# One row's input loaded by eight indirect transfers from GpSimd in place of one transfer from SyncE

## Chip, cores and metric

The kernel runs on 1 core of a Trainium2 chip (8 cores on two dies). The metric is the device time of one execution in microseconds (us).

## What is computed

A transformer block over 4 batch rows of 1024 tokens with 256 channels, all float32. The reference, cut:

```python
xn = _layernorm(x)                       # x: (4, 1024, 256)
# attention: 16 heads of 16 channels, causal
q, k, v = (split_heads(xn @ W.T + b) for W, b in ((Wq, bq), (Wk, bk), (Wv, bv)))
q, k = rope(q), rope(k)
att = softmax(where(tril, q @ k.T / sqrt(16), -inf))
attn = (att @ v) @ Wo.T + bo
# feed-forward: 16 blocks of 64 hidden units, the router keeps 4 per token
mask = top_4(softmax(xn @ router_w.T + router_b))
h = relu(where(mask, xn @ w1.T + b1, 0))
ffn = where(mask, h, 0) @ w2.T + b2
out = x + attn + ffn
```

## The kernel before, in words

**Batch rows, tiles, groups.** "Row" in the kernel's title means a batch row b (0 to 3). Its 1024 tokens are NT = 8 tiles of 128 tokens; `x_sb` holds one batch row's input as 128 partitions x 8 tiles x 256 channels, so one tile of it is 128x256 (128 KB) and the whole is 1 MB. The 16 heads are worked on in 4 groups of 4 heads, so there are 16 groups n over the whole run, and group n belongs to batch row n // 4. There is one `x_sb`: batch row b + 1 is normalised in it, and transposed from it into `xnT`, while batch row b is computed.

**Order of work.** Every engine runs a list of instructions in order. The lists are written once, by a planner (`arrange`) that keeps estimated times of the engines and puts one thing after another into the order of the matrix engine (TensorE, PE); ScalarE (ACT) and VectorE (DVE) follow that order, and GpSimd (POOL) has a list of its own, `POOL_ORDER`, filled by the same planner. Nothing is reordered at run time; engines wait for each other by semaphores.

**Softmax maxima.** For each group the row maxima are found first by PE and VectorE (lines 1190, 1471 to 1482). When half of the queries of a group have them, POOL splits the maxima into three bf16 pieces (`split_maxima`, lines 935 to 944, five small instructions that wait for each other). PE then turns these pieces with one matmul (line 1199, step "maxT"; it waits on `max_pcs`, which the last instruction of the split raises), VectorE copies the result to `max_pcT` (line 1499), and SyncE (SP) places it through memory as extra rows of `q_st` (`place_maxima`, lines 744 and 746), where the scores of that group (line 1253) read them.

**Other work of POOL.** The rotation of queries and keys of the next batch row ("sin", "cos", "add": lines 880 to 885) and their cut into bf16 pieces ("high", "rest", "mid", "low": lines 899 to 908), the normalisation of the next input (line 923, one instruction for each of 8 tiles), gates of the hidden units (line 916) and biases (line 950). `POOL_ORDER` has, around the change: split of group 1, half 1; "sin" and "cos" of projection 0 of batch row 1; **split of group 2, half 0**; "add" to "low" of projection 0; all steps of projection 1; split of group 2, half 1.

**Loads of the input.** SP issues all transfers, one after the other on one queue, and waits for semaphores in that order. `load_x(b)` waits until ScalarE has taken the last transposes of batch row b - 1 out of `x_sb`, and then loads batch row b:

```python
def load_x(b):
    sp.wait_ge(s_out, S_COUNT["xnT", b - 1, NT // 2 - 1])
    sp.dma_start(x_sb[:], x_rows[b]).then_inc(x_in, 16)
```

For batch row 2 it stands in SP's order after the first placing of maxima of group 1 and before the second (`place_maxima(1, 1)`). VectorE computes mean and variance from `x_sb` later (`ln_stats`, line 1360), waiting on `x_in`.

Of the kernel before, what the change touches and what calls it, by code (L numbers as in the profile page):

```python
# [9 lines left out]
I32 = mybir.dt.int32  # L10
# [4 lines left out]
P = 128  # L15
B, T, D = 4, 1024, 256
H, HD = 16, 16
F, NBLK, TOPK = 1024, 16, 4
NT = T // P
# [491 lines left out]
S_COUNT = {what: n + 1 for n, what in enumerate(S_ORDER)}  # L511
# [4 lines left out]
def block_kernel(nc, x, wqT, bq, wkT, bk, wvT, bv, woT, bo, rwT, rb, w1T, b1, w2T, b2,  # L516
                 cos_c, sin_c, ident_c, identb_c, tri_c, late_tri_c, sel_c, wo_last_c, term_scratch, max_scratch, y_scratch, gate_scratch, out):
    with ExitStack() as ctx:
        def sb(name, shape, dt=F32):
            return ctx.enter_context(nc.sbuf_tensor(name, shape, dt))  # L520

        def sem(name):
            return ctx.enter_context(nc.semaphore(name))
# [4 lines left out]
        x_sb = sb("x_sb", [P, NT, D])  # L528
        xnT = sb("xnT", [P, 2, KB, T])
# [51 lines left out]
        guess = sb("guess", [P, NT], I32)  # L581
        square = sb("square", [P, NT])
        warm = sb("warm", [P, 2])

        x_in = sem("x_in")
        x_pair_in = [sem(f"x_pair_in{u}") for u in range(NT // 2 - 1)]
# [14 lines left out]
        s_out = sem("s_out")  # L601
# [27 lines left out]
        y_out = [sem("y_out0"), sem("y_out1")]  # L629
        y_in = [sem("y_in0"), sem("y_in1")]  # L630
        stored = [sem("stored0"), sem("stored1")]

        x_rows = x.rearrange("(b t p) d -> b p t d", p=P, t=NT)
        out_rows = out.rearrange("(b t p) d -> b p t d", p=P, t=NT)
# [8 lines left out]
        def _(sp):  # L643
            for u in range(NT // 2):
                t = slice(2 * u, 2 * u + 2)
# [35 lines left out]
# [5 lines that stand above are left out]
            def store_out(b, h):  # L686

                sp.wait_ge(m_out, M_COUNT["out", b, 2 * h + 1])
                t = slice(h * NT // 2, (h + 1) * NT // 2)
                sp.dma_start(out_rows[b, :, t, :], acc[:, t, :]).then_inc(stored[h], 16)  # L690
# [24 lines left out]
            def store_pieces(b, r):  # L715

                for piece, done in enumerate((high_done, mid_done, low_done)):
                    sp.wait_ge(done, chain(b, r))
                    for t in range(NTERM):
                        if (Q_PIECE, K_PIECE)[r % 2][t] == piece:  # L720
                            sp.dma_start(term_rows(b, r, t), pieces[:, r % 2, piece, :]).then_inc(
                                pieces_out[r // 2], 16)
# [14 lines left out]
            def place_maxima(n, half):  # L737

                if n >= GROUPS:
                    return  # L740
                sp.wait_ge(m_out, M_COUNT["maxT", n, half])
                if n:
                    sp.wait_ge(max_rows[half], n * 16)
                sp.dma_start(max_scratch[half], max_pcT[:, half, :]).then_inc(max_out[half], 16)
                sp.wait_ge(max_out[half], (n + 1) * 16)
                sp.dma_start(q_st[KROWS:SROWS, n % STACKS, :, half * HALF:(half + 1) * HALF],
                             max_scratch[half].rearrange("(k c i) m -> k c (i m)", k=NPIECE, c=GH)).then_inc(
                                 max_rows[half], 16)
# [54 lines left out]
            for b in range(B):  # L803
                n = b * NG
                more = b + 1 < B
                place_maxima(n, 1)
                if b == 0:
                    store_pieces(0, 3)
                load_stacks(n + 2)
                if b:  # L810
                    store_chosen(b)
                    store_y(n - 1, 1)
                    load_y(b - 1, 1, 2, 4)
                    load_gates(b, 0)
                    load_gates(b, 1)
                store_y(n, 0)
                place_maxima(n + 1, 0)
                if b:
                    store_out(b - 1, 0)
                    load_acc(b, 0)  # L820
                    store_out(b - 1, 1)
                    load_acc(b, 1)
                if b + 2 < B:
                    load_x(b + 2)
                elif not more:
                    sp.wait_ge(s_out, S_COUNT["xnT", B - 1, NT // 2 - 1])
                    sp.dma_start(x_sb[:, 0:2, :], wo_last_c).then_inc(wo_last_in, 16)

                place_maxima(n + 1, 1)
                if b:  # L830
                    load_gates(b, 2)
                store_y(n, 1)
                load_stacks(n + 3)
                if more:
                    store_pieces(b + 1, 0)
                store_y(n + 1, 0)
                place_maxima(n + 2, 0)
                if more:
                    store_pieces(b + 1, 1)

                place_maxima(n + 2, 1)
                if b:
                    load_gates(b, 3)
                store_y(n + 1, 1)
                if more:
                    load_stacks(n + 4)
                store_y(n + 2, 0)
                place_maxima(n + 3, 0)
                if more:
                    store_pieces(b + 1, 2)  # L850

                place_maxima(n + 3, 1)
                store_y(n + 2, 1)
                if more:
                    load_stacks(n + 5)
                    store_pieces(b + 1, 3)
                store_y(n + 3, 0)
                load_y(b, 0, 0, 2)
                load_y(b, 1, 0, 2)
                load_y(b, 0, 2, 4)  # L860
                if more:
                    place_maxima(n + 4, 0)
                else:
                    load_y(b, 1, 2, 3)
                    load_y(b, 1, 2, 3, P // 2)
# [8 lines left out]
        def _(pool):  # L874
# [51 lines left out]
            def split_maxima(n, half):  # L926

                if n == 0 and half == 0:
                    pool.wait_ge(pad_set, 6)
                pool.wait_ge(m_out, M_COUNT["max", n, ((NU if half else 4) - 1) * GH])  # L930
                if n:
                    pool.wait_ge(m_out, M_COUNT["maxT", n - 1, half])
                top = row_max[:, n % 2, half].rearrange("p h i -> p (h i)")
                done = 4 * SPLITS[n, half]
                nc.gpsimd.tensor_scalar(max_neg[:], top, -1.0, None, ALU.mult).then_inc(max_step, 1)  # L935
                pool.wait_ge(max_step, done + 1)
                high, mid, low = (max_pc[:, half, k * GH * 4:(k + 1) * GH * 4] for k in range(NPIECE))
                nc.gpsimd.tensor_copy(high, max_neg[:]).then_inc(max_step, 1)
                pool.wait_ge(max_step, done + 2)
                nc.gpsimd.tensor_tensor(max_rest[:], max_neg[:], high, ALU.subtract).then_inc(max_step, 1)  # L940
                pool.wait_ge(max_step, done + 3)
                nc.gpsimd.tensor_copy(mid, max_rest[:]).then_inc(max_step, 1)
                pool.wait_ge(max_step, done + 4)
                nc.gpsimd.tensor_tensor(low, max_rest[:], mid, ALU.subtract).then_inc(max_pcs, 1)

            def add_biases(b, h):

                t = slice(h * NT // 2, (h + 1) * NT // 2)
                pool.wait_ge(acc_in[h], b * 16 + 16)
                nc.gpsimd.tensor_tensor(acc[:, t, :], acc[:, t, :], bo_sb[:, None, :].broadcast_to([P, NT // 2, D]),  # L950
                                        ALU.add).then_inc(acc_ready[h], 1)

            nc.gpsimd.memset(chosenT[:], 0.0).then_inc(ones_set, 1)
            nc.gpsimd.memset(v_sb[:, :, :, :, HD:VW], 1.0).then_inc(ones_set, 1)
            pool.wait_ge(xn_ready, NT)
# [15 lines left out]
            for what in POOL_ORDER:  # L971
                if what[0] == "gate":
                    gate(*what[1:])
                elif what[0] == "split":
                    split_maxima(*what[1:])
                elif what[0] == "xn":
                    normalise_x(*what[1:])
                elif what[0] == "bias":
                    add_biases(*what[1:])
                elif what[0] in CHAIN[0:3]:  # L980
                    rotate(*what)
                else:
                    split(*what)
# [347 lines left out]
        def _(dve):  # L1331
# [20 lines left out]
            def ln_stats(b, *tiles):  # L1352

                for t in tiles:
                    if b == 0 and t % 2 == 0:
                        dve.wait_ge((*x_pair_in, x_in)[t // 2], 16)
                    elif b and t == 0:
                        dve.wait_ge(x_in, b * 16 + 16)
                    ln_steps[0] += 1
                    nc.vector.bn_stats(stats[:, t, :], x_sb[:, t, :]).then_inc(ln_step, 1)  # L1360

# [318 lines left out]
```

## Time and profile before

| | |
|---|---|
| time, median of 2 runs | 801.88 us (800.85 and 802.90) |
| span of the profiled execution | 801.0 us (first to last instruction; no other time of that execution is listed) |
| PE busy | 784.9 us, 98% of the span |
| VectorE, ScalarE, POOL busy | 603.6, 409.4, 336.4 us |
| transfers | 88.59 MB, mean 111 GB/s; 87.70 MB of it on SP's queue |

Times in a profile are microseconds from the first instruction of the span unless marked ns. A line such as "159.91 0.25 POOL L935 ... [4.75 <-DVE row_max L1474]" gives the start, the duration, the engine, the source line, the operation, and in brackets how long the engine had been idle before and which instruction let it go. PEld is the weight load of PE, which runs beside its matmuls; SPq is SP's transfer queue. The granted clock (PEclk) is TensorE's clock as a share of 2.4 GHz.

### The profile page before, as it was taken

What the parts mean: (1) busy time and instruction counts of PE and PEld (TensorE: products, weight loads), DVE (VectorE), ACT (ScalarE), POOL (GpSimd) and SP (SyncE); (2) the same over time, 40 slices, a digit from 0 to 9 for tenths busy, and PEclk for the clock granted to TensorE, in tenths of its full rate; (3) what the DMA queues carried; (4) which work ended last, traced back from release to release, by engine and by line L of the source; (5) the groups of instructions that cost most, each with busy time, mean ns of one, the idle gap of its engine ahead of it and who ended that gap; (6) DMA issues with size and microseconds to landing.
All of it is one profiled execution on the core that took longest, in us unless ns stands there. A gap on an engine that the chain in (4) does not pass through costs nothing.

```text
span 801.0 us, 14032 instructions
## 1 busy us (share of the span) xinstructions
PE 784.9 (98%) x4987; PEld 472.6 (59%) x4987; DVE 603.6 (75%) x1641; ACT 409.4 (51%) x862; POOL 336.4 (42%) x347
## 2 busy tenths in 40 slices
PE   8999989999999999999999999999999999999998
PEld 3677545544545566555756655665666646565675
DVE  6868968888998778587796878669586778869413
ACT  4523444756465455446373654646365445646462
POOL 4495056766241169458234227818702013112120
PEclk9999999999999999999999999999999999999999
DMA  8962523433243636242161634424060464210021
GB/s 263 283 179 80 158 69 89 177 76 112 79 148 97 160 112 179 81 134 81 29 194 37 151 99 123 169 70 141 5 201 25 102 153 108 66 42 15 3 79 54
DMA packets 66357, 88.59 MB, mean 111 GB/s; under 512 B 7360, under 2 KB 34880, under 8 KB 66288
## 3 DMA queue, kind: packets, MB, share of 16 engines
q1 hardware_dynamic: 66288, 87.70, 37.5%
q8 instruction: 39, 0.64, 0.3%
q14 instruction: 30, 0.25, 0.1%
HBM read 49.71 MB, written 37.98 MB: 109 GB/s over the span
## 4 chain that ended last, share of the span: by engine, by line
PE 89%; DVE 5%; issue 2%; POOL 1%; ACT 1%; DMA 1%; SPq 0%; DVEq 0%; ACTq 0%; POOLq 0%
PE o_bank L1271 16%; PE banks L1190 14%; PE banks L1253 14%; PE banks L1176 14%; PE banks L1160 13%; PE banks L1134 7%; PE banks L1143 3%; PE banks L1219 3%; PE banks L1257 2%; POOL x_sb L923 1%; DVE part_max L1479 1%; DVE banks L1482 1%; ACT probs L1057 1%; PE banks L1124 1%; DVE row_max L1471 1%
## 5 line engine op out<-in xcount | busy, mean ns | idle before, releaser
L1057 ACT ACTIVATE probs<-banks 128x512 f32<-128x512 f32 (+1 forms) x608 | 309.0, 585 | 289.1 <-PE banks L1257 136.2
L1253 PE MATMUL banks<-q_st,k_st 99*128 99x512 bf16 (+3 forms) x768 | 208.8, 327 | 2.9 <-DVE row_max L1482 0.7
L1190 PE MATMUL banks<-k_st,q_st 96*128 96x512 bf16 (+3 forms) x768 | 208.6, 327 | 1.1 <-DVE row_max L1474 0.4
L1479 DVE TENSOR_REDUCE part_max<-banks 128x1 f32<-128x512 f32 x256 | 159.4, 677 | 6.8 <-PE banks L1190 6.2
L1482 DVE CUSTOM_DVE_ANT_0 banks<-banks,tri,part_max 128x512 f32<-128x512 f32 (+2 forms) x192 | 108.7, 622 | 51.4 <-PE banks L1190 50.9
L1271 PE MATMUL o_bank<-probs,v_sb 128*17 128x512 f32 (+3 forms) x1536 | 133.2, 487 | 0.0
L1160 PE MATMUL banks<-xnT,w_sb 128*128 128x256 f32 x512 | 131.5, 383 | 0.5 <-DVE row_max L1471 0.5
L1482 DVE CUSTOM_DVE_ANT_0 banks<-banks,tri 128x512 f32<-128x512 f32 (+2 forms) x192 | 102.0, 578 | 28.9 <-PE banks L1190 28.8
L1176 PE MATMUL banks<-w_sb,hT 128*128 128x256 f32 x512 | 121.7, 382 | 0.0
L1253 PEld LDWEIGHTS banks<-q_st,k_st 99*128 99x128 bf16 x768 | 70.5, 97 | 73.1 <-ACT probs L1057 16.6
L1190 PEld LDWEIGHTS banks<-k_st,q_st 96*128 96x128 bf16 x768 | 69.0, 98 | 68.8 <-issue 19.5
L916 POOL TENSOR_TENSOR hT<-hT,gates 128x512 f32<-128x512 f32 x48 | 55.3, 1157 | 126.8 <-ACT hT L1043 99.4
L1160 PEld LDWEIGHTS banks<-xnT,w_sb 128*128 128x128 f32 x512 | 92.7, 189 | 20.7 <-DVE row_max L1471 1.0
L1176 PEld LDWEIGHTS banks<-w_sb,hT 128*128 128x128 f32 x512 | 94.6, 190 | 16.2 <-DVE row_max L1474 0.5
L935 POOL TENSOR_SCALAR max_neg<-row_max 128x16 f32<-128x16 f32 x32 | 8.1, 253 | 212.9 <-DVE row_max L1471 136.5
L1271 PEld LDWEIGHTS o_bank<-probs,v_sb 128*17 128x17 f32 x1536 | 40.1, 97 | 85.2 <-issue 62.4
L1043 ACT ACTIVATE hT<-banks,b_sb 128x256 f32<-128x256 f32 x128 | 60.3, 474 | 47.8 <-PE banks L1165 27.5
L1257 PE MATMUL banks<-identb,tri 128*128 128x128 bf16 (+1 forms) x320 | 73.6, 230 | 0.0
L1482 DVE DVE_READ_ACCUMULATOR2_ANT row_max<- 128x1 f32 x384 | 53.8, 140 | 0.0
L880 POOL TENSOR_TENSOR rope_sb<-rope_sb,sin_sb 128x1024 f32<-128x1024 f32 x14 | 32.9, 2349 | 28.6 <-DVE rope_sb L1404 28.6
L1517 DVE STREAM_TRANSPOSE o_bank<-o_bank 128x512 f32<-128x512 f32 x31 | 22.6, 728 | 27.6 <-PE o_bank L1271 27.5
L923 POOL TENSOR_SCALAR x_sb<-x_sb,mv,rstd 128x256 f32<-128x256 f32 x24 | 29.0, 1222 | 32.7 <-DVE rstd L1383 32.7
(106 smaller groups left out, 788.4 us busy)
## 6 DMA issues: line engine op xcount, KB each, us to landing
term_scratch<-pieces SPq DMA_DIRECT2D x84, 256.0 KB, 3.1
q_st<-term_scratch SPq DMA_DIRECT2D x16, 768.0 KB, 6.0
k_st<-term_scratch SPq DMA_DIRECT2D x16, 768.0 KB, 8.4
y_scratch<-o_norm SPq DMA_DIRECT2D x31, 256.0 KB, 2.4
gates<-gate_scratch SPq DMA_DIRECT2D x24, 256.0 KB, 6.3
acc<-in_x SPq DMA_DIRECT2D x8, 512.0 KB, 3.9
rope_sb<-y_scratch SPq DMA_DIRECT2D x15, 256.0 KB
out<-acc SPq DMA_DIRECT2D x7, 512.0 KB, 2.9
```

The costliest lines, as they stand in the source:

```text
L916: nc.gpsimd.tensor_tensor(hT[:, blocks, :], hT[:, blocks, :], gates[:, q % 2, blocks, :], ALU.mult).then_inc(gated, 1)
L1043: nc.scalar.activation(hT[:, m, :], filled("hid", b, q, m)[:, 0:QTR], ACT.Relu, bias=b1_sb[:, m:m + 1]).then_inc(s_out, 1)
L1057: nc.scalar.activation(probs[:, h:h + shared(k), PROBS_AT[u]:PROBS_AT[u] + w], bank, ACT.Exp, scale=SCALE).then_inc(s_out, 1)
L1134: last = nc.tensor.matmul(bank, w[:, k, mb * P:(mb + 1) * P], xnT[:, b % 2, k, c * HALF:(c + 1) * HALF], start=(k == 0), stop=(k == KB - 1))
L1160: last = nc.tensor.matmul(bank[:, 0:QTR], w1_sb[:, k, m * P:(m + 1) * P], xnT[:, b % 2, k, tokens], start=(k == 0), stop=(b > 0 and k == K ...
L1176: last = nc.tensor.matmul(bank[:, 0:D], hT[:, m, t % 2 * P:(t % 2 + 1) * P], w2_sb[:, m, :], start=(m == 0), stop=(m == FB - 1))
L1190: last = nc.tensor.matmul(bank[:, d], q_st[0:KROWS, at, h + d, i * P:(i + 1) * P], k_st[0:KROWS, at, h + d, c * HALF:c * HALF + w], start= ...
L1253: last = nc.tensor.matmul(bank[:, i], k_st[0:SROWS, at, h + i, j * P:(j + 1) * P], q_st[0:SROWS, at, h + i, q0:q0 + w], start=(i == 0), st ...
L1257: last = nc.tensor.matmul(bank[:, :, 0:P], tri_k, identb[:, None, :].broadcast_to([P, shared(k), P]), start=False, stop=True)
L1271: last = nc.tensor.matmul(o_bank[h * OW:h * OW + VW, q0:HALF], v_sb[:, b % 2, j, g * GH + h, :], probs[:, h, PROBS_AT[u]:PROBS_AT[u] + HAL ...
L1479: ins = nc.vector.tensor_reduce(part_max[:, h, at:at + 1], bank[:, 0:w], AX.X, ALU.max)
L1482: ins = nc.vector.tensor_tensor_reduce(bank[:, 0:w], bank[:, 0:w], tri[:, HALF - w:HALF], 1.0, least, ALU.add, ALU.max, to)
```

## The change

For batch row 2 alone, SP no longer issues the transfer. POOL issues eight indirect transfers instead, one for each tile of 128 tokens: each takes the row numbers of its 128 partitions from a table `rows_of`, which POOL fills once at the start (iota: row 2048 + 128 t + p for partition p, tile t). POOL issues them right ahead of the split of group 2, half 0, after the same wait for the transposes of batch row 1. VectorE waits for all eight (semaphore `gathered`, 8 x 16) before the statistics of batch row 2. Batch rows 0, 1 and 3 are loaded as before.

```diff
+        rows_of = sb("rows_of", [P, NT], I32)
...
-                if b + 2 < B:
+                if b + 2 < B and b:
                     load_x(b + 2)
+                elif b + 2 < B:
+                    pass
...
+            def gather_x(b):
+
+                pool.wait_ge(s_out, S_COUNT["xnT", b - 1, NT // 2 - 1])
+                for t in range(NT):
+                    nc.gpsimd.indirect_dma_start(x_sb[:, t, :], None, x,
+                                                 bass.IndirectOffsetOnAxis(ap=rows_of[:, t:t + 1], axis=0)).then_inc(gathered, 16)
...
+            nc.gpsimd.iota(rows_of[:], [[P, NT]], base=2 * T, channel_multiplier=1).then_inc(rows_set, 1)
             nc.gpsimd.memset(chosenT[:], 0.0).then_inc(ones_set, 1)
...
                 elif what[0] == "split":
+                    if what[1:] == (2, 0):
+                        pool.wait_ge(rows_set, 1)
+                        gather_x(2)
                     split_maxima(*what[1:])
...
-                        dve.wait_ge(x_in, b * 16 + 16)
+                        if b == 2:
+                            dve.wait_ge(gathered, NT * 16)
+                        else:
+                            dve.wait_ge(x_in, 16 * (1, 2, 0, 3)[b])
```

## Rows read from the trace of the kernel before

**Rows 1.** The page: busy time by engine, and the chain by engine.
```profile
PE 784.9 (98%) x4987; PEld 472.6 (59%) x4987; DVE 603.6 (75%) x1641; ACT 409.4 (51%) x862; POOL 336.4 (42%) x347
...
PE 89%; DVE 5%; issue 2%; POOL 1%; ACT 1%; DMA 1%; SPq 0%; DVEq 0%; ACTq 0%; POOLq 0%
```

**Rows 2.** Timeline of POOL around the change, 128 to 160 us.
```profile
128.82 2.36 POOL L882 TENSOR_TENSOR rope_sb<-rope_sb,cos_sb 128x1024 f32<-128x1024 f32 x1
131.15 0.26 POOL L935 TENSOR_SCALAR max_neg<-row_max 128x16 f32<-128x16 f32 x1
...
132.32 0.22 POOL L944 TENSOR_TENSOR max_pc<-max_rest,max_pc 128x16 bf16<-128x16 f32 x1
...
153.02 2.14 POOL L908 TENSOR_TENSOR pieces<-rope_sb,pieces 128x1024 bf16<-128x1024 f32 x1
159.91 0.25 POOL L935 TENSOR_SCALAR max_neg<-row_max 128x16 f32<-128x16 f32 x1 [4.75 <-DVE row_max L1474]
```

**Rows 3.** PE's line 1199: two weight loads (timeline) and a piece of the chain.
```profile
136.56 0.10 PEld L1199 LDWEIGHTS banks<-identb,max_pc 128*128 128x128 bf16 x1
...
161.40 0.10 PEld L1199 LDWEIGHTS banks<-identb,max_pc 128*128 128x128 bf16 x1 [0.24 <-POOL max_pc L944]
...
136.94 0.06 PE banks L1199
```

**Rows 4.** Timeline of SP's transfer queue, 113 to 151 us.
```profile
113.86 0.41 SPq L684 DMA_DIRECT2D x_sb<-in_x  x1
122.50 0.33 SPq L744 DMA_DIRECT2D max_scratch<-max_pcT  x1
...
135.97 5.85 SPq L721 DMA_DIRECT2D term_scratch<-pieces  x6
149.76 0.32 SPq L778 DMA_DIRECT2D y_scratch<-o_norm  x1
150.18 0.37 SPq L744 DMA_DIRECT2D max_scratch<-max_pcT  x1
```

**Rows 5.** Waits of SP: total us, times, longest us.
```profile
SPq L684 <- ACT xnT L1016: 16.8, 2, 11.1
```

**Rows 6.** Statistics of row 2's input: count, ns min/median/max, first and last start.
```profile
L1360 DVE BATCH_NORM_STATS2 stats<-x_sb x8: 404/410/420, 204.4 to 217.1; 128x6 f32<-128x256 f32 x8
```

**Rows 7.** Waits of POOL at the start: total us, times, longest us.
```profile
POOL k_st L957 <- DVE x_sb L1395: 10.6, 1, 10.6
```

**Rows 8.** Transfers: 128 KB stores (median landing), 256 KB loads of `x_sb` (min/median/max).
```profile
out<-acc SPq DMA_DIRECT2D x4, 128.0 KB, 1.8
...
L646 SPq DMA_DIRECT2D x_sb<-in_x x4: 434/453/469, 0.7 to 2.7; - x4
...
DMA to landing us min/median/max: 2.8/3.2/4.2
```

**Rows 9.** POOL's instruction over one tile of `x_sb` (ns min/median/max).
```profile
L923 POOL TENSOR_SCALAR x_sb<-x_sb,mv,rstd x24: 1213/1219/1256, 102.6 to 426.8; 128x256 f32<-128x256 f32 x24
```

**Rows 10.** Timelines of ScalarE and VectorE: first work behind line 1199.
```profile
140.50 1.08 ACT L1057 ACTIVATE probs<-banks 128x512 f32<-128x512 f32 x2 [3.62 <-PE banks L1253]
...
139.63 2.48 DVE L1479 TENSOR_REDUCE part_max<-banks 128x1 f32<-128x512 f32 x4 [0.74 <-PE banks L1190]
```

**Rows 11.** Timeline of PE: two waits for POOL, 109 to 113 us.
```profile
109.95 0.66 PE L1124 MATMUL banks<-ident,x_sb 128*128 128x128 f32 x4 [1.38 <-POOL x_sb L923]
...
112.35 0.85 PE L1124 MATMUL banks<-ident,x_sb 128*128 128x128 f32 x4 [1.64 <-POOL x_sb L923]
```

**Rows 12.** Windows: length, busy of PE, PEld, DVE, ACT, POOL; PEclk, DMA, GB/s.
```profile
110.00:112.00 2.00, 0.71 (x5) 0.43 (x5) 0.61 (x4) 0.60 (x1) 2.00 (x2) 1.00 0.00 0
112.00:114.00 2.00, 1.65 (x6) 1.13 (x7) 0.44 (x2) 0.60 (x1) 0.30 (x1) 0.67 0.00 0
114.00:116.00 2.00, 2.00 (x4) 0.82 (x3) 0.11 (x2) 0.00 (x0) 0.00 (x0) 0.50 0.52 100
```

**Rows 13.** Timeline of ScalarE: the next projection's first half.
```profile
162.03 0.69 ACT L1029 ACTIVATE rope_sb<-banks,bqk_sb 128x512 f32<-128x512 f32 x1 [1.22 <-PE banks L1134]
```

More of the change, by code:

```diff
@@ L631, in block_kernel @@
         stored = [sem("stored0"), sem("stored1")]
+        rows_set = sem("rows_set")
+        gathered = sem("gathered")
         x_rows = x.rearrange("(b t p) d -> b p t d", p=P, t=NT)
```

## Prediction

> **What bounds the kernel now.** The page comes first. The matrix engine (PE) is busy for 98% of the span and holds 89% of the chain that ended last [rows 1]. So nothing done on GpSimd (POOL) or SyncE (SP) costs or saves time by itself. It does so only by making PE wait, or by ending a wait of PE. The question is therefore whether some PE instruction stands close behind the place where the change puts new work.
>
> The diff puts it on POOL, ahead of the split of the row maxima of group 2, half 0. I read POOL's timeline there [rows 2]. The reader is to see that POOL has no idle time at that point: the cosine product ends at 128.82 + 2.36 = 131.18 us, the split starts at 131.15 and its last instruction ends at 132.32 + 0.22 = 132.54. The next idle time of POOL is the 4.75 us ahead of the split of half 1, at 159.91; the piece chain before it ends at 153.02 + 2.14 = 155.16.
>
> Then who waits for that split. PE turns the split's result (max_pc) with one matmul on line 1199, and it waits there for max_pcs. PE executes in order, so everything after it waits too. Its weight load starts at 136.56, and the matmul lies on the chain that ended last [rows 3]. From the end of the split to that load there are 136.56 - 132.54 = 4.02 us. This is the cover: any delay of POOL up to 4.0 us is hidden, and any more is PE idle time, microsecond for microsecond, on an engine that has nothing else in its order to do.
>
> **What is removed from SP.** One issue of 0.41 us at 113.86, with the wait ahead of it for the last transposes of row 1 (16.8 us over two such waits, the longest 11.1) [rows 4, 5]. The next thing in SP's order is the store of maxima for group 1, half 1, which waited until 122.50 for its own data [rows 4]. SP thus reaches that wait earlier and waits longer: nothing gained. No one waited for the data either: the first statistics on row 2's input start at 204.4 us [rows 6], 90 us after the transfer was issued. The removed step is worth 0.
>
> **What is added on POOL ahead of the loop.** One iota of 128x8 integers. POOL sat idle for 10.6 us ahead of its third memset, waiting for VectorE [rows 7]; the iota stands before that wait and is covered many times over: 0. If that cover were gone it would cost a small POOL instruction; those of the split take 0.22 to 0.26 us [rows 2].
>
> **What is added ahead of the split.** Two waits and eight indirect transfers.
> - The wait on rows_set is for an instruction of the first microseconds: 0. The wait on the last transposes of row 1 is the one that SP held before, and it let SP go at 113.86 [rows 4], 17 us before POOL gets there: 0.
> - The eight transfers are the unknown. The trace of before has no transfer issued by POOL, so I bound what one keeps POOL busy. From below: SP's issue of the whole megabyte, 0.41 us [rows 4]. From above: POOL is held until each transfer has landed; 128 KB stores landed in 1.8 us and the 256 KB loads into x_sb in 2.8 us at the least [rows 8]. In between lies the nearest row: POOL's own instruction over one such 128x256 tile, 1.22 us, eight of them for a row of the batch [rows 9]. I take 1.22. It is the same engine, the same tile and the same count, and one issue has to handle 128 row numbers, which is more work than SP's plain transfer and less than waiting for a landing. So D = 8 x 1.22 = 9.8 us. The ends are 8 x 0.41 = 3.3 and 8 x 2.8 = 22.4.
> [...]
>
> **The stall.** The split ends D later, at 142.3, and PE's weight load moves from 136.56 to there: 9.8 - 4.0 = 5.7 us of PE idle time. Does anything give it back? Only if ScalarE or VectorE had a backlog to clear during the stall. They had none: ahead of their first work behind this point ScalarE idled 3.62 us and VectorE 0.74, both for PE [rows 10]. So nothing comes back.
>
> **The clock.** PE's granted clock is part of the price. Earlier in the same trace PE waited twice for POOL, 1.38 and 1.64 us, and was busy 0.71 us of 110 to 112; behind that the granted clock stood at 0.67, then 0.50 (the lower of its two levels, 1.2 GHz) and returned [rows 11, 12]. The loss there is (1 - 0.67) x 2 + (1 - 0.50) x 2 = 1.7 us. An idle stretch of 5.7 us is longer, so I add 1.7.
>
> **What stands behind the eight transfers on POOL.** The rest of the rotation of projection 0 and all of projection 1's, with their pieces (up to 155.16), then the split of half 1. All of it moves by D, everything paced by PE moves by 5.7, so relative to its readers it is 4.0 us later. The split of half 1 had 4.75 us of idle time ahead of it [rows 2], so it still starts when its maxima are there, with 0.7 us to spare; PE's line 1199 at 161.40 had waited 0.24 us for it [rows 3], so this is the place that comes next if the first one is mis-sized. SP's piece stores (from 135.97, 5.85 us) end 8 us before the store of values at 149.76 and the placing of maxima at 150.18, which wait for other things [rows 4]; 4.0 of these 8 are used. ScalarE writes the next projection into the buffer of projection 0 at 162.03 [rows 13], 6.9 us after the end of both chains; 4.0 of these are used: covered. The input itself lands by about 144 (131.2 + 9.8 + 2.8) and is needed at 204 [rows 6]: covered.
>
> **Sum.** 5.7 + 1.7 = 7.4 us on the profiled execution, whose span is 801.0 us (no other time of it is shown; the two timed runs are 800.85 and 802.90, so span and run time agree within their scatter). Against the median, 801.88 + 7.4 = 809.3; I say 809, 0.9% more. What a measurement of this kernel can tell from no change is about 2%, here 16 us.
>
> **Rivals.**
> - A, not slower: the issues are hidden. If one keeps POOL for 0.50 us or less, 8 x 0.50 = 4.0 fits the cover and PE never waits: 801.9. For it: SP's issue, 0.41, and SP's short ones of 0.33 to 0.36 [rows 4]. Against it: on POOL even instructions over 16 columns take 0.22 to 0.26 [rows 2], and an issue with 128 addresses is more than one of those.
> - B, slower by about 2%: POOL is held until each transfer lands, 1.8 to 2.8 us each [rows 8]. At 2.3, D = 18.4, the stall 14.4, with the clock 16.1: 818. At 2.8 it is 822. For it: a transfer of 128 separate rows is handled by the engine itself, and nothing here shows that it runs ahead. Against it: SP issues six piece stores in a row, without waiting for landings, in 5.85 us and less [rows 4].
> [...]
> - C, faster: SP, free of its 11.1 us wait, does something earlier. It doesn't, as its next wait ended at 122.50 whatever the queue did before [rows 4]; no row gives it more than 0, so 801.9 at best, and a chance only for what I don't see.
> - D, the change doesn't do what it says: the rows would have to be others, or the transfers be moved. The list is 2048 + 128t + p for partition p and tile t, which is row 2 of the batch in the old layout. No chance worth a number.
>
> **How the numbers follow.** Forecast (0.55 to 1.8 us per transfer: 802.3 to 814): 0.72. A: 0.12. B: 0.15. C: 0.01. The range goes from 801 (A, with the scatter of the two runs) to 818 (the middle of B); above it lies the upper half of B, 0.08 to 0.10, below it C. Slower by over 2% begins at 817.9, which needs 2.25 us per transfer: 0.10. Faster by over 2% has no mechanism: 0.01. Within 2%: 0.89.
>
> **What the profile after would show.** POOL: about 10 us more from the end of the cosine product to the start of the split. Eight transfers on a queue of their own, issued near 131 us, and SP without its 113.86 line. PE: idle ahead of line 1199 near 142, put down to POOL's max_pc; directly behind it a granted clock below 1, for some 3 us; the second line 1199, 25 us later, with no more than tenths of idle time. From there to the end everything shifted by the same amount. The prediction is wrong if the gap on POOL is not near 10 us (then the sum follows from 4.0 us less than that gap), if PE's idle time is less than the gap minus 4.0 (then someone gave it back), or if a second PE wait for POOL shows up at the split of half 1.

## The result, and the profile after

The changed kernel takes 815.7 us (median of 2 runs, 815.67 and 815.73) against 801.88: 1.0159 times as long, 95% interval 1.0134 to 1.0185, or 13.8 us more. The profiled execution has a span of 813.7 us against 801.0. The direction and the place were forecast, but 13.8 us are nearly twice the forecast 7.4. That the time lies in the stated range (801 to 818) is luck in part: the prices that the forecast itself allowed for an issue end at 814, and 815.7 lies between them and the 818 of rival B, up to which the range was drawn.

First the page: PE is as long busy as before (784.7 us), but its share of the chain that ended last fell from 89% to 85% [rows 1], and POOL and "issue" took it.

```profile
PE 784.7 (96%) x4987; PEld 472.2 (58%) x4987; DVE 603.8 (74%) x1641; ACT 409.3 (50%) x862; POOL 344.1 (42%) x356
...
PE 85%; DVE 5%; issue 4%; POOL 3%; ACT 1%; DMA 1%; SPq 0%; POOLq 0%; DVEq 0%; ACTq 0%
```

The timeline of POOL, which answers to rows 2:

```profile
127.29 2.36 POOL L887 TENSOR_TENSOR rope_sb<-rope_sb,cos_sb 128x1024 f32<-128x1024 f32 x1
129.82 1.18 POOL L955 DMA_INDIRECT x_sb<-in_x,rows_of  x1 [0.17 <-issue]
131.30 0.95 POOL L955 DMA_INDIRECT x_sb<-in_x,rows_of  x1 [0.30 <-issue]
...
137.55 0.94 POOL L955 DMA_INDIRECT x_sb<-in_x,rows_of  x1 [0.30 <-issue]
144.72 0.95 POOL L955 DMA_INDIRECT x_sb<-in_x,rows_of  x1 [6.23 <-issue]
145.71 0.29 POOL L940 TENSOR_SCALAR max_neg<-row_max 128x16 f32<-128x16 f32 x1
...
167.61 2.13 POOL L913 TENSOR_TENSOR pieces<-rope_sb,pieces 128x1024 bf16<-128x1024 f32 x1
172.57 0.26 POOL L940 TENSOR_SCALAR max_neg<-row_max 128x16 f32<-128x16 f32 x1 [2.83 <-DVE row_max L1493]
```

The reader is to see three things. Behind a first issue of 1.48 us the next ones follow at 1.25 us from start to start (131.30 to 137.55 is 5 x 1.25). The eighth starts 6.23 us after the end of the seventh, and the profile names no releaser ("issue"). It was not the work of another engine that held POOL: VectorE did nothing from 135.88 to 147.52 us, ScalarE nothing from 135.35 to 153.15. From the end of the cosine product (129.65) to the split (145.71) there are 16.1 us where there were none.

PE and the granted clock, which answer to rows 3 and 12 (timeline, then windows: length, busy PE, PEld, DVE, ACT, POOL, granted clock, DMA share, GB/s):

```profile
147.19 0.29 PE L1215 MATMUL banks<-identb,max_pc 128*128 128x128 bf16 x1 [11.77 <-POOL max_pc L949]
...
174.48 0.22 PE L1215 MATMUL banks<-identb,max_pc 128*128 128x128 bf16 x1
...
138.00:140.00 2.00, 0.00 (x0) 0.00 (x0) 0.00 (x0) 0.00 (x0) 0.50 (x1) 0.57 1.05 246
...
146.00:148.00 2.00, 0.81 (x5) 0.26 (x9) 0.48 (x3) 0.00 (x0) 1.70 (x6) 0.50 0.21 66
148.00:150.00 2.00, 2.00 (x16) 0.52 (x12) 1.03 (x1) 0.00 (x0) 1.94 (x2) 0.50 0.00 0
150.00:152.00 2.00, 2.00 (x21) 0.65 (x14) 0.00 (x0) 0.00 (x0) 1.92 (x2) 0.52 0.29 109
152.00:154.00 2.00, 2.00 (x10) 1.24 (x9) 1.72 (x3) 0.85 (x2) 1.86 (x3) 1.00 0.77 285
```

PE stands idle until the split is done. The granted clock fell from 1.00 to 0.50 during the idle time and stayed there for the first 4.8 us of work behind it: 0.81 x 0.50 + 2 x 0.50 + 2 x 0.48 = 2.4 us of work lost. No other level than these two stands in the thirteen profiled executions here. At 0.50 the next matmul starts 0.21 us behind one of 256 columns in bf16 (execution of before, at 112.99: 1.2 columns per ns), at 1.00 it starts 0.22 us behind one of 512 (this one, from 191.35: 2.3 per ns). The second line 1215 shows no idle time, as forecast.

SP's queue, which answers to rows 4: the line at 113.86 is gone. The piece stores moved with POOL (150.58 against 135.97, 14.6 us later), the store of values and the placing of maxima behind them with PE (12.6 us later).

```profile
131.19 0.37 SPq L738 DMA_DIRECT2D q_st<-term_scratch  x1
131.60 0.59 SPq L738 DMA_DIRECT2D k_st<-term_scratch  x1
150.58 6.07 SPq L724 DMA_DIRECT2D term_scratch<-pieces  x6
162.41 0.32 SPq L781 DMA_DIRECT2D y_scratch<-o_norm  x1
162.82 0.37 SPq L747 DMA_DIRECT2D max_scratch<-max_pcT  x1
```

The two lines 738 are the stack loads: SP brings the pieces of keys and queries for a later group into `k_st` and `q_st`, 768 KB each. They start while the gather is being issued, and the transfer engines are busy with a share of about 1 from 136 to 142 us (1.03 to 1.06). The gather's transfers land late beside them, 6.6 us for the seventh against 2.7 for the eighth, which comes behind them ("to landing" counts from the start of an issue until all of its data has arrived). The lines are the source view of line 955, with ns min/median/max of an issue and then us to landing, for all eight and for the seventh alone:

```profile
L955 POOL DMA_INDIRECT x_sb<-in_x,rows_of x8: 942/946/1181, 129.8 to 144.7; - x8
...
DMA to landing us min/median/max: 2.7/7.0/8.6
...
DMA to landing us min/median/max: 6.6/6.6/6.6
```

The seventh lands at 137.55 + 6.6 = 144.1. Less the pause of 0.30 us that stands ahead of the others, the eighth is let go at 144.72 - 0.30 = 144.4.

**The ledger of the two profiled executions.** The changed kernel reaches the end of the cosine product 1.5 us earlier (129.65 against 131.18): in the execution of before the clock had fallen at 112 to 116 [rows 12], in this one it had not, though PE waited there just as long (timeline of PE, then the windows of rows 12):

```profile
110.11 0.66 PE L1140 MATMUL banks<-ident,x_sb 128*128 128x128 f32 x4 [1.38 <-POOL x_sb L928]
112.52 0.66 PE L1140 MATMUL banks<-ident,x_sb 128*128 128x128 f32 x4 [1.64 <-POOL x_sb L928]
...
112.00:114.00 2.00, 1.49 (x8) 0.99 (x9) 0.55 (x2) 0.60 (x1) 0.46 (x1) 1.00 0.00 0
114.00:116.00 2.00, 2.00 (x16) 1.20 (x15) 0.73 (x3) 0.96 (x3) 0.00 (x0) 1.00 0.00 0
```

PE's weight load for line 1215 starts at 147.19; without the gather it would have been at 136.56 - 1.53 = 135.03 [rows 3], so it is 12.2 us late. That is the gap of 16.1 less the cover of 4.0. From there to the end it takes 813.7 - 147.2 = 666.5 us against 801.0 - 136.6 = 664.4: 2.1 us more, about the 2.4 of the clock. Together -1.5 + 12.2 + 2.1 = 12.8, and the spans differ by 12.7.

The rivals: the last transfer waits for landings whatever the space (T), going round the space once costs a fixed time (F), or seven under way are the limit (C).

### The profile page after: what moved, and what is told of

Same layout as the page of the kernel before. It is cut to its first block, busy times and chain, and to the rows that moved or that the text cites. A ratio compares the mean times of both kernels' runs of the same rounds, so it can differ in the third digit from the quotient of the medians.

```text
span 813.7 us, 14041 instructions
## 1 busy us (share of the span) xinstructions
PE 784.7 (96%) x4987; PEld 472.2 (58%) x4987; DVE 603.8 (74%) x1641; ACT 409.3 (50%) x862; POOL 344.1 (42%) x356
## 4 chain that ended last, share of the span: by engine, by line
PE 85%; DVE 5%; issue 4%; POOL 3%; ACT 1%; DMA 1%; SPq 0%; POOLq 0%; DVEq 0%; ACTq 0%
PE o_bank L1287 16%; PE banks L1206 14%; PE banks L1269 13%; PE banks L1192 13%; PE banks L1176 13%; PE banks L1150 6%; PE banks L1159 3%; PE banks L1235 3%; PE banks L1273 2%; POOL x_sb L928 1%; POOL x_sb L955 1%; DVE part_max L1498 1%; DVE banks L1501 1%; DVE row_max L1490 1%; DVE banks L1488 1%
## 5 line engine op out<-in xcount | busy, mean ns | idle before, releaser
L1287 PE MATMUL o_bank<-probs,v_sb 128*17 128x512 f32 (+3 forms) x1536 | 135.3, 493 | 0.0
```

Of the source, the lines that this page charges most:

```text
L1287: last = nc.tensor.matmul(o_bank[h * OW:h * OW + VW, q0:HALF], v_sb[:, b % 2, j, g * GH + h, :], probs[:, h, PROBS_AT[u]:PROBS_AT[u] + HAL ...
```

## The experiments

Ratios are to the kernel before, run on the same chip beside them (its medians there 803.3, 803.8 and 802.9 us). Kernels stand in the order in which they ran.

**e1_ring72.** More reserved space.

```diff
-dynamic_dma_scratch_size=1024
+dynamic_dma_scratch_size=1152
```

> [...] Theory R (space): the eighth transfer waited 6.2 us because the reserved space holds seven transfers and the eighth has to wait until earlier ones drain; with room for one more all eight issues follow each other at 1.25 us, POOL's gap is 10.0 us instead of 16.2, PE idles 5.5 to 6 us on its line 1215 instead of 11.8, and the time is 809 us (808 to 811). Rival T (the eighth transfer waits for landings, or only seven may be under way, whatever the space): unchanged, 815.7.

Measured: 815.8 us, ratio 1.0160 (1.0120 to 1.0199), and the eighth still waits. POOL's timeline:

```profile
137.40 0.94 POOL L955 DMA_INDIRECT x_sb<-in_x,rows_of  x1 [0.30 <-issue]
144.87 0.94 POOL L955 DMA_INDIRECT x_sb<-in_x,rows_of  x1 [6.53 <-issue]
```

The expectation of R missed; either R is wrong, or 1152 bytes are still too few.

**e2_stacks_later.** The stack loads out of the gather's way.

```diff
-                load_stacks(n + 3)
+                if b:
+                    load_stacks(n + 3)
                 if more:
                     store_pieces(b + 1, 0)
+                if not b:
+                    load_stacks(n + 3)
```

> The changed kernel with the load of the stacks of group 3 (two transfers of 768 KB) moved in SyncE's order behind the stores of the pieces of projection 0, so that the gather has the transfer engines to itself; the reserved space stays at 1024 bytes. Theory R with traffic (the seven transfers stay in the space because the stack loads hold up their draining): the eighth transfer waits under 1 us, PE idles 5.5 to 7 us, 809 to 810 us. Rival F (going round the space once costs a fixed 6 us): the eighth still waits about 6 us, 815 to 816.

Measured: 813.0 us, ratio 1.0129 (1.0091 to 1.0166). The eighth's wait falls from 6.2 to 2.3 us, not under 1, and PE idles 7.9 us, so neither expectation met the size (POOL's timeline, the landing times of these eight and of the seventh alone, and PE's wait):

```profile
137.17 0.94 POOL L958 DMA_INDIRECT x_sb<-in_x,rows_of  x1 [0.30 <-issue]
140.45 0.95 POOL L958 DMA_INDIRECT x_sb<-in_x,rows_of  x1 [2.33 <-issue]
...
DMA to landing us min/median/max: 2.7/2.8/3.5
...
DMA to landing us min/median/max: 2.7/2.7/2.7
...
PE banks L1218 <- POOL max_pc L952: 7.9, 1, 7.9
```

The wait is no fixed 6 us (F falls). The seventh transfer, issued at 137.17, lands 2.7 us later, at 139.9; the eighth is let go by 140.45 - 0.30 = 140.15. So it waits for the landing of the seventh, the last one under way, and the traffic of the stack loads only makes that landing late (6.6 us in the changed kernel, 2.7 here).

**e3_seven.** Seven by POOL, the eighth tile by SP (the loop runs to 7; SP loads `x_sb[:, 7:NT, :]` at the old place).

> Seven indirect transfers on POOL; the eighth tile is loaded by SyncE at the old place. Theory R: no wait, POOL's gap is 8.75 us, PE idles 8.75 - 4.0 = 4.7 us, with 1.7 us of clock 808 us (807 to 809.5). Rival T by landings (the last transfer, whichever it is, waits for the others): about 6 us more, 814 to 815.

Measured: 810.0 us, ratio 1.0079 (1.0050 to 1.0107). No issue waits and PE idles 4.6 us at its line 1216. The last of the seven doesn't wait for landings, so T falls.

**e5_in_idle_time.** All eight on POOL, at other places.

```diff
-                    if what[1:] == (2, 0):
+                    split_maxima(*what[1:])
+                    if what[1:] == (2, 1):
                         pool.wait_ge(rows_set, 1)
-                        gather_x(2)
-                    split_maxima(*what[1:])
+                        gather_x(2, range(4))
...
                 else:
                     split(*what)
+                    if what == ("low", 1, 2):
+                        gather_x(2, range(4, NT))
```

> All eight indirect transfers stay on POOL, but four are issued behind the split of group 2, half 1, and four behind the last piece of projection 2, where POOL idled 5.6 and 7.2 us in the kernel before. Theory: the cost was only that PE's line 1215 stood 4.0 us behind the old place; here 4 x 1.25 = 5.0 us fit the idle time, PE doesn't wait, 801 to 803 us. Rival (transfers of POOL cost something wherever they stand, through the transfer engines or the memory port): 804 us or more.

Measured: 802.9 us, ratio 0.9994 (0.9974 to 1.0014). The 13.8 us are gone with all eight transfers still on POOL. And the eighth waited here too (POOL's timeline, and the landing times of the fourth and of the seventh):

```profile
165.68 0.94 POOL L955 DMA_INDIRECT x_sb<-in_x,rows_of  x1 [0.30 <-issue]
...
181.82 1.03 POOL L955 DMA_INDIRECT x_sb<-in_x,rows_of  x1 [0.15 <-issue]
184.40 0.95 POOL L955 DMA_INDIRECT x_sb<-in_x,rows_of  x1 [0.30 <-issue]
187.97 0.95 POOL L955 DMA_INDIRECT x_sb<-in_x,rows_of  x1 [2.62 <-issue]
...
DMA to landing us min/median/max: 2.7/2.7/2.7
...
DMA to landing us min/median/max: 3.0/3.0/3.0
```

Four of the seven before it had landed by 165.68 + 2.7 = 168.4, 17 us before its wait began, so only three were under way, and it waited all the same, until the seventh (184.40 + 3.0 = 187.4) had landed. A limit on the number under way (C) can't do that; an order in space, whose end the eighth reaches, can.

**e8_three.** Three by POOL at the place of the change, five tiles by SP (the loop runs to 3; SP loads `x_sb[:, 3:NT, :]`).

> Three indirect transfers on POOL at the place of the change, the other five tiles in one transfer of SyncE at the old place. Theory (cover): POOL's gap is 3 x 1.25 + 0.1 = 3.9 us, which is under the 4.0 us between split and PE's line 1199 in the kernel before, so PE doesn't wait for it (at most 0.2 us), and the time is that of the kernel before (ratio 0.997 to 1.003). Rival (each transfer costs PE its 1.25 us, cover or not): 1.005 or more.

Measured: 803.3 us, ratio 0.9996 (0.9977 to 1.0015). The split starts 3.9 us behind the end of the cosine product (128.13 + 2.35 = 130.48), and PE's weight load has no wait ahead of it (timelines of POOL and of PE's weight loads):

```profile
128.13 2.35 POOL L888 TENSOR_TENSOR rope_sb<-rope_sb,cos_sb 128x1024 f32<-128x1024 f32 x1
130.65 1.18 POOL L956 DMA_INDIRECT x_sb<-in_x,rows_of  x1 [0.17 <-issue]
134.38 0.29 POOL L941 TENSOR_SCALAR max_neg<-row_max 128x16 f32<-128x16 f32 x1
...
135.88 0.10 PEld L1216 LDWEIGHTS banks<-identb,max_pc 128*128 128x128 bf16 x1
```

The cover of 4.0 us is real: three transfers cost nothing.

**e9_space768.** Less reserved space.

```diff
-dynamic_dma_scratch_size=1024
+dynamic_dma_scratch_size=768
```

> The changed kernel with the reserved space cut from 1024 to 768 bytes per partition. Theory R (the transfers fill the space in order, and the one that no longer fits waits until all before it have landed): an earlier transfer than the eighth waits, the sixth if the space is used as given, the fourth if it is rounded down; behind the wait the space is free again. The waiting transfer starts after the landing of the one before it, and PE idles 11 to 16 us, 815 to 820 us. Rival C (seven under way are the limit, whatever the space): the eighth alone waits 6 us, as in the changed kernel, ratio 1.016.

Measured: 818.6 us, ratio 1.0186 (1.0146 to 1.0226). Now the sixth waits, and the two behind it don't (POOL's timeline):

```profile
134.82 0.95 POOL L955 DMA_INDIRECT x_sb<-in_x,rows_of  x1 [0.30 <-issue]
142.42 0.96 POOL L955 DMA_INDIRECT x_sb<-in_x,rows_of  x1 [6.66 <-issue]
143.68 0.95 POOL L955 DMA_INDIRECT x_sb<-in_x,rows_of  x1 [0.30 <-issue]
```

With less space fewer fit, so the number is not fixed, and C falls. No run shows what stands in the space, but an estimate from these runs bounds its size: if all transfers take the same, seven in 1024 bytes leave at most 146 to each, and eight need at most 1024 + 146 = 1170. That 1152 bytes are too few for eight (e1_ring72) and 768 for six fits in with it.

**e6_plain.** Plain transfers of the same tiles, no row numbers.

```diff
-                    nc.gpsimd.indirect_dma_start(x_sb[:, t, :], None, x,
-                                                 bass.IndirectOffsetOnAxis(ap=rows_of[:, t:t + 1], axis=0)).then_inc(gathered, 16)
+                    nc.gpsimd.dma_start(x_sb[:, t, :], x_rows[b][:, t, :]).then_inc(gathered, 16)
```

> Eight plain transfers of the same tiles issued by POOL at the same place, no row numbers read. [...] Rival (the reading of 128 row numbers is what costs): 0.5 us or less each, PE doesn't wait for the first seven; 802 to 806 us, or 809 if the eighth waits.

Measured: 814.4 us, ratio 1.0127 (1.0090 to 1.0164). Seven issues take 3.97 us, 0.57 each on average, and the eighth waits 9.1 (POOL's timeline):

```profile
133.04 3.97 POOL L955 DMA_DIRECT2D x_sb<-in_x  x7
146.11 0.55 POOL L955 DMA_DIRECT2D x_sb<-in_x  x1 [9.11 <-issue]
```

The rival's price, 0.5 us or less, is a little under the 0.57, and its times, 802 to 806 us or 809 with a wait of the eighth, are 5 us and more too short. Of the 1.25 us of an indirect issue 0.57 are what a plain one takes and 0.68 come with the row numbers; the time is nearly that of the changed kernel because issues that are done sooner only wait longer at the eighth (9.11 us against 6.23).

**e4_behind_split.** The gather behind the split of half 0, with the stack loads as in e2_stacks_later.

> The gather stands behind the split of group 2, half 0, instead of ahead of it, and the stack loads are later as in e2_stacks_later (so POOL's gap is 12 us). Theory: PE no longer waits at line 1215 for half 0. The delay goes to the pieces and to the split of half 1, which had 4.75 us of idle time ahead of it; PE waits there for 12.2 - 4.75 = 7.5 us, 810 to 814 us, no gain against e2_stacks_later. Rival (only the place ahead of the split matters): 802 to 804 us.

Measured: 810.9 us, ratio 1.0093 (1.0063 to 1.0123). PE doesn't wait at half 0, but the rest missed: PE's long wait is not for POOL but for the later stack load (PE's timeline; the half 1 weight load behind it waits 1.55 us for POOL).

```profile
164.40 1.03 PE L1211 MATMUL banks<-k_st,q_st 96*128 96x512 bf16 x2 [5.01 <-DMA k_st<-term_scratch]
```

The stack loads had moved behind SP's waits for pieces that the gather delays, so this kernel tells nothing of the place alone. f3_behind_ring76 does.

**f1_ring76.** The sharp test of R: more than the 1170 bytes that eight need at most by the estimate under e9_space768.

```diff
-        guess = sb("guess", [P, NT], I32)
-        square = sb("square", [P, NT])
+        guess = recip[:, NT:2 * NT].bitcast(I32)
+        square = recip[:, 0:NT]
...
-dynamic_dma_scratch_size=1024
+dynamic_dma_scratch_size=1216
```

> The changed kernel with 1216 bytes per partition reserved (VectorE's two small scratch tiles of the layer norm share the memory of another to make room). [...] So no transfer waits, POOL's gap is 10.1 us, PE idles 5.9 us, ratio 1.0095 (1.007 to 1.012). Rival C (seven at most, whatever the space): the eighth waits 6 us and the ratio stays at 1.016.

Measured: 809.4 us, ratio 1.0093 (1.0057 to 1.0129). The eighth follows at 1.25 us, and PE idles 5.9 us (timelines of POOL and PE):

```profile
137.75 0.95 POOL L955 DMA_INDIRECT x_sb<-in_x,rows_of  x1 [0.31 <-issue]
139.00 0.95 POOL L955 DMA_INDIRECT x_sb<-in_x,rows_of  x1 [0.30 <-issue]
139.99 0.29 POOL L940 TENSOR_SCALAR max_neg<-row_max 128x16 f32<-128x16 f32 x1
...
141.47 0.29 PE L1215 MATMUL banks<-identb,max_pc 128*128 128x128 bf16 x1 [5.85 <-POOL max_pc L949]
```

What R says of the size is shown: 64 bytes more than in e1_ring72 take the wait away, with the stack loads where they were. (Two small tiles of VectorE share memory here to make room; nothing else differs.)

**f2_plain_ring76.** e6_plain with the space of f1_ring76.

> Eight plain transfers by POOL as in e6_plain, with 1216 bytes. Theory R: no wait, 8 x 0.57 = 4.6 us on POOL, 0.6 us beyond the cover of 4.0, no fall of the clock, ratio 1.001 (0.998 to 1.003). Rival C: the eighth waits 9 us as in e6_plain, ratio 1.013.

Measured: 803.6 us, ratio 0.9999 (0.9982 to 1.0017). Eight issues in a row take 4.5 us, and PE's matmul waits 0.16 us for the split:

```profile
132.74 4.50 POOL L955 DMA_DIRECT2D x_sb<-in_x  x8
```

**f3_behind_ring76.** The gather behind the split, with room, the stack loads where they were.

> The eight indirect transfers behind the split of group 2, half 0, instead of ahead of it, with 1216 bytes and the stack loads where they were. Theory: POOL is 10.1 us late at the split of half 1, which had 4.75 us of idle time; PE waits 5.3 us at line 1215 for half 1 and nothing at half 0, with the clock ratio 1.008 (1.006 to 1.011). Rival (only the place ahead of the split costs, the rest of POOL's list has slack): ratio 1.000 to 1.003.

Measured: 810.2 us, ratio 1.0095 (1.0066 to 1.0124). PE waits at half 1 instead of at half 0, 4.73 us (expected 5.3):

```profile
165.25 0.23 PE L1217 MATMUL banks<-identb,max_pc 128*128 128x128 bf16 x1 [4.73 <-POOL max_pc L949]
```

The place behind the split has about the same cover as the one ahead of it, as POOL's list of before said (4.75 and 4.0 us), so it wins nothing.

No kernel of these beats the one before: e5_in_idle_time, e8_three and f2_plain_ring76 equal it, as nobody there waits for the input.

## Why the prediction came out as it did

- **Where the cost falls: right.** PE's line 1199 of before (1215 after) is where the time went, put down to POOL's max_pc. Without the gather's delay there (e5_in_idle_time) the ratio is 0.9994.
- **The cover of 4.0 us: right.** Gap less PE's delay is 16.1 - 12.2 = 3.9 in the changed kernel; e8_three put 3.9 us in front of it for nothing.
- **D, the time of the eight issues: missed.** The term was 8 x 1.22 = 9.8 us; POOL's gap is 16.1. The price of one issue was near (1.25 against 1.22), by luck in part: it was borrowed from an instruction that computes on a tile. The sum of 10 us holds where there is room: f1_ring76, which the forecast didn't mean, has a gap of 10.2 us and a ratio of 1.0093, and 809.3 / 801.88 is 1.0092. What the step left out is that only so many go ahead without a wait as dynamic_dma_scratch_size has room for: five at 768 bytes (e9_space768), seven at the 1024 here, eight at 1216 (f1_ring76). The eighth waits until the seventh has landed, 6.2 us here beside the stack loads. With the measured gap the prediction's own sum gives 16.1 - 4.0 + 1.7 = 13.8 us, so this one term accounts for nearly all of the miss. The prediction bounded issue and landing as alternatives for all eight alike; it was issue for seven and landing for the last.
- **Rival B (POOL held until each lands): wrong as a mechanism**, near in its time (818): seven are issued 1.25 us apart, less than the 2.7 us that the quickest landing takes. Rival A needed 0.50 us per issue; not even a plain one is that short (0.57), though with room eight plain ones take 4.5 us and PE's matmul waits only 0.16 us (f2_plain_ring76).
- **The clock: right that it falls, on a weak row.** 1.7 forecast, 2.1 to 2.4 in the changed kernel, where the clock was at 0.50 for about 4.8 us of work behind the idle time; in f1_ring76, whose wait of 5.9 us is near the 5.7 of the forecast, windows of 2 us from 140 give 0.53 x 0.50 + 2 x 0.50 + 2 x 0.34 = 1.9. But the rows that the 1.7 came from [rows 11, 12] don't show that waits of 1.38 and 1.64 us bring the clock down: all thirteen profiled executions have these two waits (1.38 to 1.40 and 1.64), and the clock fell behind them in six and stayed at 1.00 in seven, the changed kernel among them. What decides it stays open.
- **Nothing given back: right.** ScalarE and VectorE idled through PE's wait, and the tail got longer, not shorter.
- **The wait at half 1: right.** The second line 1215 of the changed kernel has no idle time; POOL kept 2.83 us ahead of its split. The 0.7 us forecast for it left out the prediction's own clock term: PE, slowed by some 2 us, came later with the maxima. Removed SP issue and iota: nothing seen of either in the time.

## What to carry to other kernels

Before work is put on an engine that is "42% busy", find the first waiter behind that place on the engine that sets the end, and measure the microseconds of cover there; then look for the idle times in the same list, where the same work costs nothing (e5_in_idle_time). Count POOL's transfers against dynamic_dma_scratch_size: the one that no longer fitted made POOL wait for a landing, 2.3 us in e2_stacks_later and 6.2 in the changed kernel, beside the stack loads. A plain transfer took less than half of POOL's time of an indirect one (0.57 against 1.25 us), so one whose addresses are known beforehand shouldn't be a gather.

## What the runs showed of the hardware

- An indirect transfer of 128 rows of 1 KB keeps POOL for 1.25 us, a plain one of the same bytes for 0.57 us on average, when the space has room (the changed kernel and f1_ring76; e6_plain, and 0.56 in f2_plain_ring76).
- With dynamic_dma_scratch_size at 768 the sixth such transfer waits, at 1024 and 1152 the eighth, at 1216 none of eight. POOL waits until the last transfer under way has landed (144.1 us, let go at 144.4, in the changed kernel; 139.9 and 140.15 in e2_stacks_later), even where the earliest ones had landed 17 us before (e5_in_idle_time: a wait of 2.6 us); behind the wait it goes on at 1.26 us from start to start (e9_space768).
- The wait has no releaser in the profile. It stands as "issue" ahead of a transfer, 6.23 us, between neighbours of 0.30.
- The same waits of PE (1.38 to 1.40 and 1.64 us near 112 us) stood in all thirteen executions; the granted clock fell to 0.50 behind them in six (0.50 at 114 to 116 in the kernel before) and stayed at 1.00 in seven.
- Not separated: whether the waiting transfer needs all of the earlier ones landed or only the last; they land in order here (in the changed kernel the fourth at 141.9, the sixth at 142.9, the seventh at 144.1 us).
